# Another order for the MLP's inner products and gates, between two chunks of tokens

**Profile.** How to read it: one execution, slowest core, us unless ns; L and a number is a source line. 1 busy time by engine, 2 the same in 40 slices (tenths; PEclk the granted TensorE clock), 3 DMA queues, 4 the chain that set the end, 5 groups by cost and what they waited for, 6 DMA issues and landing times.

```text
span 178.7 us, 4125 instructions; the slowest of 8 cores (177.1 to 178.7 us)
## 1 busy us (share of the span) xinstructions
PE 159.6 (89%) x1593; PEld 106.5 (60%) x1593; DVE 125.1 (70%) x272; ACT 113.8 (64%) x310; POOL 20.4 (11%) x32
## 2 busy tenths in 40 slices
PE   0599989999989999999899989988889988798992
PEld 0368667665555446567896658654224756686781
DVE  1847797437999958999626562879997899553353
ACT  2614766996585636989645688646551899945830
POOL 6024592000000000023100000000000022200000
PEclk9999999999999999999999999999999999999999
DMA  6499980025223071000000002332344000000002
GB/s 140 114 264 322 318 286 6 6 96 205 86 72 105 0 192 47 4 0 4 2 4 0 2 0 73 130 107 104 117 119 116 4 2 4 0 6 0 0 4 59
DMA packets 7039, 13.92 MB, mean 78 GB/s; under 512 B 848, under 2 KB 5332, under 8 KB 6636
## 3 DMA queue, kind: packets, MB, share of 16 engines
q1 hardware_dynamic: 6840, 13.50, 24.8%
q10 hardware_dynamic: 180, 0.15, 0.3%
HBM read 6.44 MB, written 0.26 MB: 38 GB/s over the span
## 4 chain that ended last, share of the span: by engine, by line
PE 51%; DVE 28%; ACT 9%; DMA 6%; issue 4%; SPq 1%; POOL 1%; ACTq 0%; DVEq 0%
PE bank L516 13%; DVE both L1362 6%; PE bank L1006 6%; PE bank L859 5%; DMA both<-both 4%; DVE qk L1373 4%; DVE negb L1453 3%; PE bank L804 3%; PE bank L763 3%; PE bank L780 3%; PE bank L510 2%; ACT a_prob L1172 2%; PE bank L634 2%; ACT both L1098 2%; DMA x_tok<-x 2%
## 5 line engine op out<-in xcount | busy, mean ns | idle before, releaser
L1362 DVE TENSOR_TENSOR both<-both,tab_s 128x1024 f32<-128x1024 f32 (+2 forms) x16 | 22.2, 1387 | 6.3 <-DMA both<-both 6.3
L1172 ACT ACTIVATE a_prob<-bank,negb,inv_norm 128x128 f32<-128x128 f32 x40 | 17.9, 471 | 8.3 <-DVE negb L1450 7.2
L1098 ACT ACTIVATE both<-bank,first_s 128x256 f32<-128x256 f32 (+2 forms) x32 | 16.4, 513 | 8.6 <-PE bank L516 4.4
L516 PE MATMUL bank<-hT,wb_s 128*128 128x256 f32 (+2 forms) x64 | 19.9, 426 | 1.1 <-DVE hT L1514 0.7
L502 POOL TENSOR_TENSOR a_prob<-a_prob,recb 128x512 f32<-128x512 f32 x6 | 6.2, 1039 | 120.0 <-DVE recb L1482 120.0
L516 PEld LDWEIGHTS bank<-hT,wb_s 128*128 128x128 f32 x64 | 11.0, 189 | 6.4 <-issue 1.7
L1102 ACT ACTIVATE sq<-bank 128x256 f32<-128x256 f32 (+2 forms) x32 | 13.5, 422 | 0.0
L780 PE MATMUL bank<-first_s,a_prob 128*128 128x128 f32 x72 | 11.2, 283 | 1.8 <-DVE a_prob L1470 1.2
L1179 ACT ACTIVATE a_prob<-bank,negb,inv_norm 128x128 f32<-128x128 f32 x32 | 12.8, 495 | 0.0
L1373 DVE TENSOR_TENSOR qk<-both 128x512 f32<-128x512 f32 (+2 forms) x16 | 12.3, 768 | 0.0
L1006 PE MATMUL bank<-hT,w_g 128*128 128x256 f32 (+5 forms) x48 | 12.1, 394 | 0.0
(11 more groups left out here) (179 smaller groups left out, 341.3 us busy)
## 6 DMA issues: line engine op xcount, KB each, us to landing
both<-both SPq DMA_DIRECT2D x16, 128.0 KB, 2.1
both<-both SPq DMA_DIRECT2D x12, 160.0 KB, 2.2
wb_s<-wb SPq DMA_DIRECT2D x2, 768.0 KB, 12.7
tab_s<-tabs SPq DMA_DIRECT2D x1, 1280.0 KB, 10.4
late_s<-late SPq DMA_DIRECT2D x1, 1152.0 KB, 17.1
fold_s<-fold SPq DMA_DIRECT2D x1, 1098.0 KB, 14.3
vS<-vB SPq DMA_DIRECT2D x4, 256.0 KB, 3.1
both<-both SPq DMA_DIRECT2D x4, 192.0 KB, 2.8
```

The lines of the kernel that those rows point to most:

```text
L516: mm = pe.matmul(bank[0:m, i % RING, 0:n], lhs, rhs, start=(q == 0), stop=(q == len(parts) - 1))
L1098: act.activation(both[:, jb % RAWS // 2, 0, jb % 2, 0:w], bank[:, i % RING, 0:w], ACT.Identity, scale=vec_s[:, g:g + 1]).then_inc(raw_rdy, 1)
L1172: ins = act.activation(prob[:, t % 2, 0, h, :], s_bank[t % 2][:, 0, h * P:(h + 1) * P], ACT.Exp, bias=negb[:, t % 2, 0, h:h + 1], scale=scale,
L1362: dve.tensor_tensor(z, z, tab_s[:, r:r + 2, s].unsqueeze(2).to_broadcast([P, 2, 2, w]), ALU.mult).then_inc(prod_rdy, 1)
```

**Timings so far.**

| | before |
|---|---|
| time, median of 3 runs | 181.51 us (181.46 to 182.84) |
| the profiled execution | 180.48 us, span 178.7 us |
| span over the 8 cores | 177.1 to 178.7 us |
| busy PE / DVE / ACT / POOL | 89% / 70% / 64% / 11% |
| chain that ended last: PE / DVE / ACT / DMA | 51% / 28% / 9% / 6% |
| of it L1006, the inner products | 6% |
| granted clock of TensorE | full in all 40 slices |

**Computes.**

```python
def _layer(x, wqkv, qs, ksc, wo, lg, lb, w1, b1, w2, b2):
    h = shift_token(x)
    qkv = h @ wqkv
    ...                                   # l2norm, rotary, local attention
    x = x + o @ wo
    h = shift_token(x)
    h = layernorm(h) * lg + lb
    h = h @ w1 + b1                       # 128 -> 2 * 341
    a, g = jnp.split(h, 2, axis=-1)
    h = a * jax.nn.gelu(g, approximate=False)
    return x + h @ w2 + b2                # 341 -> 128

# the group branch ends with
    ff = jax.nn.gelu(h2 @ Wf1 + bf1, approximate=False) @ Wf2 + bf2   # 128 -> 512 -> 128
    x = x + ff
```

**Change tried.** The order of the blocks becomes (0,0), (0,1), (1,0), (0,2), (1,1), (1,2) on the three engines, in both layers. TensorE computes the first chunk's output ahead of the second chunk's third pair, in both layers (in layer 1 it stood behind it). In layer 0 the mean product of the second layer norm comes behind the first inner product instead of ahead of it; the group branch's products q = 2 and 3 go from before all inner products to behind the first chunk's third pair, their copies on VectorE from before `layernorm(l, 1)` to between the gates (1,0) and (0,2); other banks hold the group branch's products; and one warming product is left of two.

```diff
+HIDDEN_ORDER = ((0, 0), (0, 1), (1, 0), (0, 2), (1, 1), (1, 2))
...
-MLP_WARM, CENTRE_WARM, WINDOW_WARM = (2, 3), 2, 4
-A_HIDDEN_BANK = (6, 6, 6, 6, 5, 7, (USE0["wo0"] + 1) % RING, (USE0["wo0"] + 2) % RING)
+MLP_WARM, CENTRE_WARM, WINDOW_WARM = (1, 3), 2, 4
+A_HIDDEN_BANK = (6, 6, 6, 6, (USE0["wo0"] + 2) % RING, (USE0["wo0"] + 3) % RING, 7, (USE0["wo0"] + 1) % RING)
...
+def hidden_n(l, c, f):
+
+    return l * len(HIDDEN_ORDER) + HIDDEN_ORDER.index((c, f))
...
                     def mlp_output(c):
-                        pe.wait_ge(hidden_gated, (l * CHUNKS + c + 1) * 3)
+                        pe.wait_ge(hidden_gated, hidden_n(l, c, 2) + 1)
...
-                        pe.wait_ge(hn_rdy, (l + 1) * CHUNKS + 1)
-                        mlp_hidden(0, 0, 0)
+                    pe.wait_ge(hn_rdy, (l + 1) * CHUNKS + 1)
+                    mlp_hidden(0, 0, 0)
                     pe.wait_ge(ln_copied, l + 1)
                     pe.matmul(turn_bank[0][:, 0:w], ones_s[:, :], sq[:, 1, 0:w], start=True, stop=True).then_inc(ln_mean_rdy, 1)
-                    if l == 0:
-                        a_hidden(1, 2)
-                        a_hidden(1, 3)
-                        pe.wait_ge(hn_rdy, (l + 1) * CHUNKS + 1)
-                        pe.wait_ge(a_hidden_kept, 5)
-                        mlp_hidden(0, 0, 0)
                     pe.wait_ge(early_log, l + 1)
                     mlp_hidden(0, 0, 1)
-                    if l == 0:
-                        pe.wait_ge(a_hidden_kept, 6)
                     mlp_hidden(0, 1, 0)
-                    if l == 0:
-                        pe.wait_ge(a_hidden_kept, 8)
                     mlp_hidden(0, 1, 1)
-                    mlp_hidden(0, 2, 0)
-                    mlp_hidden(0, 2, 1)
                     keep_warm(MLP_WARM[l], bank[:, hidden_place(l, 1, 0, 0), :])
                     pe.wait_ge(hn_rdy, (l + 1) * CHUNKS + 2)
                     mlp_hidden(1, 0, 0)
                     pe.wait_ge(ln_log, l + 1)
                     mlp_hidden(1, 0, 1)
-                    pe.wait_ge(hidden_gated, tiles + 1)
+                    if l == 0:
+                        pe.wait_ge(a_hidden_kept, 5)
+                    mlp_hidden(0, 2, 0)
+                    if l == 0:
+                        pe.wait_ge(a_hidden_kept, 6)
+                    mlp_hidden(0, 2, 1)
+                    if l == 0:
+                        pe.wait_ge(hidden_gated, hidden_n(0, 0, 1) + 1)
+                        a_hidden(1, 2)
+                        a_hidden(1, 3)
+                    pe.wait_ge(hidden_gated, hidden_n(l, 0, 0) + 1)
                     mlp_hidden(1, 1, 0)
-                    pe.wait_ge(hidden_gelu, tiles + 1)
                     mlp_hidden(1, 1, 1)
                     if l == 0:
-                        mlp_output(0)
-                    pe.wait_ge(hidden_gated, tiles + 2)
+                        pe.wait_ge(a_hidden_kept, 8)
+                    mlp_output(0)
+                    pe.wait_ge(hidden_gated, hidden_n(l, 0, 1) + 1)
                     mlp_hidden(1, 2, 0)
-                    pe.wait_ge(hidden_gelu, tiles + 3)
+                    pe.wait_ge(hidden_gated, hidden_n(l, 0, 2) + 1)
                     mlp_hidden(1, 2, 1)
-                    if l:
-                        mlp_output(0)
-                    else:
+                    if l == 0:
                         pe.wait_ge(shift_rdy, 5)
...
-                    for c in range(CHUNKS):
-                        for f in range(len(HID_T)):
-                            mlp_gelu(c, f)
-                            if l == 0 and c and f < 2:
-                                a_gelu(f)
+                    for c, f in HIDDEN_ORDER:
+                        mlp_gelu(c, f)
+                        if l == 0 and (c, f) in ((0, 2), (1, 1)):
+                            a_gelu(c)
...
                     if l == 0:
-                        for q in range(A_FF):
-                            a_hidden(1, q)
+                        a_hidden(1, 0)
+                        a_hidden(1, 1)
...
                     layernorm(l, 1)
-                    for f in range(3):
-                        gated(0, f)
+                    gated(0, 0)
+                    gated(0, 1)
                     gated(1, 0)
+                    if l == 0:
+                        a_hidden(1, 2)
+                        a_hidden(1, 3)
+                    gated(0, 2)
                     gated(1, 1)
```

More of the change, by code:

```diff
@@ L1009, in mlp_output @@
                     def mlp_output(c):
-                        pe.wait_ge(hidden_gated, (l * CHUNKS + c + 1) * 3)
+                        pe.wait_ge(hidden_gated, hidden_n(l, c, 2) + 1)
                         product(ffn_use(l, c), [(w2_s[0:w, l, f, :], oT[0:w, f, fc(l, c)]) for f, (_, w) in enumerate(HID_T)])
-                    w, tiles = width(fc(l, 1)), l * CHUNKS * 3
+                    w = width(fc(l, 1))
                     pe.wait_ge(shift_rdy, l * 4 + 4)
@@ L1063, in _ @@
                             if k == 1:
-                                pe.wait_ge(hidden_gelu, tiles + 6)
+                                pe.wait_ge(hidden_gelu, len(HIDDEN_ORDER))
                             query_key(1, 0, k)
@@ L1307, in mlp_gelu @@
                         w, wc = HID_T[f][1], width(fc(l, c))
-                        n = (l * CHUNKS + c) * 3 + f
+                        n = hidden_n(l, c, f)
                         act.wait_ge(hidden_full, 2 * n + 2)
```

**Estimate beforehand.** The prediction took TensorE to end last in layer 1 and to run without idle time behind layer 0's first output. Its sum was 181.5 + 1.6 + 0.4 = 183.5 us; it predicted 183.4 us, range 182.4 to 184.2.

**Effect.** The kernel now needs 1.0% more time.

| | before | after |
|---|---|---|
| time, median | 181.49 us (4 runs, 180.76 to 182.84) | 183.56 us (4 runs, 183.03 to 183.78) |
| ratio to before | | 1.0105, 95% interval 1.0067 to 1.0142 |
| the profiled execution | 180.48 us, span 178.7 us | 183.64 us, span 181.8 us |
| busy PE / DVE / ACT | 89% / 70% / 64% | 88% / 69% / 62% |

A forecast was written before the change was run, and what follows sets the result against it.

The forecast's parts named there:

- In layer 1 TensorE is what ends last, and the last Gelu and gate are hidden behind the first output.: Layer 1's MLP before the change: TensorE ends last, at about 174.3 us; the last gate, over at 172.86, is covered.
- The first chunk's third gate decides when the first output can start, at 171.2 us.: Layer 1: the first chunk's third pair takes a place whose gate ended at 171.14 us; the output runs 171.2 to 172.5.
- The last output then starts and ends 1.6 us later.: End of layer 1: last pair until 173.4 us, then Gelu and gate uncovered; last output at about 174.6, 1.6 us later.
- Layer 0 costs 0.4 us: Gelu starts later, and the third gate stands behind two copies.: Layer 0: mean product behind a 0.54 us inner product, gate behind two copies; gate ends at 103.75 us, costing 0.4 us.
- TensorE runs without idle time behind the first output, and so the layer 0 delay is passed on whole.: After layer 0's first output: TensorE has no idle time, so the 0.4 us delay is passed on.
- The other side: no stall in layer 0, and layer 1's wait partly uncovered, 182.3 us.: Both layers: gates without stall, 0.2 us kept from the warming matmul, layer 1 wait about 1.0 us; 182.3 us, no separate chance.

**Why the prediction was right.**

The prediction was 183.4 us (182.4 to 184.2), from 181.5 and two terms, 1.6 for layer 1 and 0.4 for layer 0; the kernel took 183.56 us, against 181.49 before. The side, the mechanism and the place were right; both terms were a little small, and one reason given on the way doesn't hold (below). The two stages lost 1.80 and 0.49 us, 2.3 together, where the medians differ by 2.1 and the ratio gives 1.9 (1.2 to 2.6). So that the forecast lies within 0.2 us of the median is in part luck.

**The main cause: in layer 1 the first chunk's output was moved ahead of the second chunk's last pair of inner products, and with that the last Gelu and gate lost their cover.** From the centring product of layer 1's second layer norm, the first product of the stage, to VectorE's last sum the kernel took 12.06 us where it had taken 10.26, on all eight cores. With the first output put back behind the last pair and the rest of the change kept, it was 10.27 us. With this one move made in the kernel before, it was 11.57 us. So 1.31 us are the move alone, 0.49 us come only with the move and the new order of the blocks together, and the new order alone costs nothing that can be measured here (0.01 us).

- *In layer 1 TensorE is what ends last, and the last Gelu and gate are hidden behind the first output.* Right. Before, the chain of waits stayed on TensorE for 24 matmul instructions in a row. After, TensorE stood idle for 0.22 us before the first output and for 1.07 us before the last one, and the chain ran product, Gelu (0.48), gate (0.49), output.
- *The first chunk's third gate decides when the first output can start, at 171.2 us.* Right: that is 6.94 us behind the centring product, and it was 6.93 (172.47 less 165.54).
- *The last output then starts and ends 1.6 us later.* The mechanism was right, the term too small: it was 1.80. From the first output to the last one 3.53 us passed (172.47 to 176.00), where I had 3.4. What was mis-sized is the output itself. I took half of 2.65 us, from two outputs that ran back to back; behind its wait the first one held TensorE for 1.42 us (172.47 to 173.89), and in the kernel before with the move alone, where it doesn't wait, for 1.32 us. The sum that reads the last output started 1.60 us behind it; before, with 1.32 us for the first of the two outputs, it is 1.52 us (an estimate from 171.68 and 174.52). That makes about 0.1 us at each of the two restarts. The 1.07 us from the last pair's start to its Gelu and the 1.04 us through Gelu and gate were as worked out.
- *Layer 0 costs 0.4 us: Gelu starts later, and the third gate stands behind two copies.* Right in kind, and 0.48 us to the first sum. With the mean product alone put back in front, 0.25 us came back; with the two copies alone put behind the gate, 0.34 us. Before the second of these I had expected 0.2 us at most, so I had the two in the wrong order of size. The rows say why: the Gelu of the gate was over at 103.13 us, but the copies ahead of the gate waited for group products of TensorE until 103.44, and the gate started at 104.28. And those products were late themselves, as they waited for the gate of (0,1), and with it for the later Gelu (4.81 us behind the centring product, 4.41 before).

  The stage can be added up from the rows, as an estimate. Before, the first output started 8.23 us behind the centring product; one warming product less (0.22) makes 8.01. In the changed kernel the last pair ahead of the output started at 7.40 us, with the mean product put back in front at 7.15, so the mean product's place costs 0.25. The output started 1.24 us behind that pair, which needs 0.86 in a stream, so the wait for the gate costs 0.38. Together that is 8.64 us, as measured. The remaining 0.07 us are the output's, which took longer here too. A kernel with both put back wasn't run.
- *TensorE runs without idle time behind the first output, and so the layer 0 delay is passed on whole.* The reason doesn't hold: TensorE waited 0.67 us for VectorE ahead of layer 1's projections, before and after alike. Up to there the delay was passed on all the same (0.49 us), as this wait is for a chain that starts with the late output. Behind it that is open. From layer 0's centring product to layer 1's the mean over the cores was 69.14 us before, 69.51 after (+0.37) and 69.55 with layer 1's output put back (+0.41). But it was 69.33 in the kernel before with the output moved in layer 1 alone, whose layer 0 is unchanged, and 69.02 in the changed kernel with the copies behind the gate, whose layer 0 stage is 0.15 us longer than before. So one profile's mean moves by 0.2 us without a cause in this stage. Within one kernel the distance differs between cores by 0.3 us and more. What the times say is that with layer 1's output put back 0.8 us of loss (0.1 to 1.4) are left.
- *The other side: no stall in layer 0, and layer 1's wait partly uncovered, 182.3 us.* It didn't come: both waits came in full, and the 0.2 us of the removed warming product only made layer 0's loss smaller.

When Gelu can start depends on a load of ScalarE's function table. In layer 0 of the changed kernel the load took 1.28 us; it started 0.01 us behind the end of Exp, and Gelu 0.02 us behind the load. The Trainium skill, "ScalarE: Activation LUTs", section "What ACT_TABLE_LOAD costs", gives about 1.28 us for the load and about 1.38 us more for a drain at every switch to another set. For the load the trace agrees; the drain isn't there, and the trace decides. By the page's sum, an estimate, Gelu would start 1.4 us later. These are ScalarE's rows:

```profile
99.35 0.42 ACT L1326 ACTIVATE both<-both 128x256 f32<-128x256 f32 x1
99.78 1.28 ACT L1327 ACT_TABLE_LOAD   x1
101.08 1.31 ACT L1316 ACTIVATE sq<-bank,bias 128x320 f32<-128x320 f32 x3
```

The Trainium skill, "Perfetto Trace Analysis", section "Optimization Strategy", says to look for the gaps of the engine that matters within the stretch in question and for what releases them. This case agrees: TensorE's busy share over the whole span went from 89% to 88% only, while the gap of 1.07 us in the last stage names the gate that it waited for.

**What to carry to other kernels.**

Where products of one engine pass through two others and come back, count for the last group what TensorE still has to do while its Gelu and gate run. Here an output of 1.3 us covered a round trip of 1.2 us (171.68 to 172.90: 0.20 to the Gelu, 0.47, 0.48 and the hand-overs); moved to the other side of the last group, it covered nothing that was needed, and that move alone made the stage 1.31 us longer. And look at the in-order queue of every engine that the moved work passes through: two copies of 0.9 us together, ahead of a gate that an output waits for, cost 0.34 us, though VectorE was idle for 31% of the span.

**What the runs showed of the hardware that was not expected.**

- The same output held TensorE longer behind a wait than in a stream: its six matmul instructions of 260 columns took 1.42 us behind a wait of 0.22 us (changed kernel, layer 1) and 1.32 us without one (the kernel before with the output moved). In layer 0 it was 1.70 us behind a wait of 0.21 us and 1.62 us before; with the copies behind the gate, where the wait was all but gone (0.03 us), it was still 1.72 us. So what lengthens it isn't shown.
- The time at which cores reached the same product, with the same code ahead of it, differed by up to 2.7 us between the cores of one execution (93.6 to 96.3 us), while the distances within the MLP stages agreed to 0.02 us. A difference of 0.3 us that a single total can't show was plain there.
- The granted clock fell during the last stores, with no matmul left to run, so it cost nothing: from 178.0 to 181.0 us it was 0.54 to 0.90 on five of the eight cores of the changed kernel, and 0.50, the lower level of 1.2 GHz, on one of them from 179 to 180 us. It isn't the output's new place that makes it fall: with layer 1's output put back it was 0.65 to 0.92 on six cores in the same stretch, and in the last 3 us of the kernel before 0.85 and 0.86 on two. In each case TensorE had ended its work before.
